# Quantised integers turned by a transposing DMA in place of TensorE transposes

**Profiler page.** How to read it: one execution, slowest core, us unless ns; L and a number is a source line. 1 busy time by engine, 2 the same in 40 slices (tenths; PEclk the granted TensorE clock), 3 DMA queues, 4 the chain that set the end, 5 groups by cost and what they waited for, 6 DMA issues and landing times.

```text
span 367.9 us, 5692 instructions
## 1 busy us (share of the span) xinstructions
PE 340.9 (93%) x2239; PEld 277.5 (75%) x2239; DVE 146.2 (40%) x316; ACT 90.9 (25%) x174; POOL 106.4 (29%) x104
## 2 busy tenths in 40 slices
PE   7499967958979999999999999999999999999994
PEld 7368435746868888888878887888888888888883
DVE  4222516567160427042614352334325431634063
ACT  1211017151231314032403140313032212221110
POOL 5400201178050207020802160216022502341144
PEclk9978799878999999999999999999999999999999
DMA  7999934300320032302231123123122311020103
GB/s 225 265 332 408 389 135 92 134 0 2 114 43 3 0 116 43 116 38 79 43 116 57 59 52 107 57 64 94 58 82 53 83 57 59 12 68 0 59 26 146
DMA packets 15471, 35.75 MB, mean 97 GB/s; under 512 B 2148, under 2 KB 2404, under 8 KB 15318
## 3 DMA queue, kind: packets, MB, share of 16 engines
q1 hardware_dynamic: 14674, 34.00, 29.1%
q0 software_dynamic: 384, 0.79, 0.8%
q10 hardware_dynamic: 388, 0.60, 0.6%
HBM read 23.84 MB, written 8.39 MB: 88 GB/s over the span
## 4 chain that ended last, share of the span: by engine, by line
PE 83%; DMA 4%; DVE 4%; issue 3%; ACT 2%; SPq 2%; POOL 1%; POOLq 0%; DVEq 0%; ACTq 0%
PE pY L925 16%; PE pY L927 15%; PE pY L926 15%; PE acc L973 14%; DMA a_raw<-in_A_dram 2%; PE pT L957 2%; PE pG L901 2%; PE pG L902 2%; PE pY L945 2%; PE acc L790 2%; PE pY L837 1%; DMA lora_r<-bb_lo 1%; PE acc L925 1%; PE pH L913 1%; PE pG L790 1%
## 5 line engine op out<-in xcount | busy, mean ns | idle before, releaser
L925 PE MATMUL pY<-wb_hi,x1h 128*128 128x512 f32 x240 | 99.1, 413 | 4.1 <-DVE wb_lo L687 3.7
L927 PE MATMUL pY<-wb_hi,x1h 128*128 128x512 f32 x240 | 95.2, 397 | 0.0
L926 PE MATMUL pY<-wb_lo,x1h 128*128 128x512 f32 x240 | 94.9, 395 | 0.0
L350 POOL TENSOR_TENSOR x1h<-xr,x1h 128x512 fp32r<-128x512 f32 x32 | 40.8, 1296 | 115.7 <-ACT x1h L479 115.7
L357 POOL TENSOR_TENSOR xr<-scaled,xr 128x512 f32<-128x512 f32 x28 | 35.7, 1285 | 106.3 <-DVE scaled L729 106.3
L925 PEld LDWEIGHTS pY<-wb_hi,x1h 128*128 128x128 f32 x240 | 45.9, 191 | 13.6 <-issue 4.2
L706 DVE TENSOR_REDUCE mag<-pY 128x1 f32<-128x512 f32 x30 | 20.7, 690 | 85.5 <-PE pY L945 85.5
L927 PEld LDWEIGHTS pY<-wb_hi,x1h 128*128 128x128 f32 x240 | 45.7, 191 | 10.3
L926 PEld LDWEIGHTS pY<-wb_lo,x1h 128*128 128x128 f32 x240 | 45.9, 191 | 7.8
L973 PE MATMUL acc<-a_t,w_t 128*128 128x256 bf16 x448 | 51.3, 273 | 0.0
L973 PEld LDWEIGHTS acc<-a_t,w_t 128*128 128x128 bf16 x448 | 42.7, 98 | 8.0 <-issue 3.3
(11 more groups left out here) (162 smaller groups left out, 356.1 us busy)
## 6 DMA issues: line engine op xcount, KB each, us to landing
xr<-in_x_dram SPq DMA_DIRECT2D x16, 512.0 KB, 4.0
out_dram<-xr SPq DMA_DIRECT2D x15, 512.0 KB, 3.1
w_t<-in_W_dram SPq DMA_DIRECT2D x8, 512.0 KB, 19.0
wb_raw<-in_Wb_dram SPq DMA_DIRECT2D x8, 512.0 KB, 13.5
xst<-in_x_dram SPq DMA_DIRECT2D x6, 512.0 KB, 15.2
lora_r<-b SPq DMA_DIRECT2D x24, 64.0 KB, 2.3
r<-ub SPq DMA_DIRECT2D x21, 64.0 KB, 2.3
w_raw<-in_W_dram SPq DMA_DIRECT2D x1, 1024.0 KB, 7.7
```

The lines of the kernel that those rows point to most:

```text
L350: nc.gpsimd.tensor_tensor(x1h[:, t % 3, ks, 1, :], xr[(t // 2) % 3][:, t % 2, ks, :], x1h[:, t % 3, ks, 0, :].bitcast(F32), ALU.subtract). ...
L925: nc.tensor.matmul(y_bank(t, half)[:, :], hi, wb_hi[:, k, cols], start=(k == 0), stop=False)
L926: nc.tensor.matmul(y_bank(t, half)[:, :], hi, wb_lo[:, k, cols], start=False, stop=False)
L927: nc.tensor.matmul(y_bank(t, half)[:, :], lo, wb_hi[:, k, cols], start=False, stop=False)
```

**Starting point.**

| | us |
|---|---|
| median of 3 runs (lowest, highest) | 369.68 (368.49, 371.29) |
| the profiled execution: its own time | 369.62 |
| its span | 367.9 |
| TensorE matmuls (PE), busy | 340.9 (93%) |
| VectorE (DVE) | 146.2 (40%) |
| GpSimd (POOL) | 106.4 (29%) |
| ScalarE (ACT) | 90.9 (25%) |
| TensorE's transposes of the integers (L957), waiting for the integers (ACT a_bf L506), all of it between 85 and 125 us | 3.6, in 2 waits, longest 2.0 |

**Computes.**

```python
def second_layer(x):
    y = x @ base_weight.T + base_bias                    # 1024 x 1024
    y = y + (x @ A[ids].T) @ B[ids].T                    # rank 16, one adapter for each batch
    mag = max(abs(y), axis=-1)                           # for each token
    a_s = where(mag == 0, 1.0, mag / 127)
    a = clip(round(y / a_s), -128, 127).astype(int8)
    acc = a.astype(int32) @ weight.astype(int32).T       # 1024 x 1024, int8 weight
    return x + acc * a_s * weight_scale.T
x = x + first_layer(x)                                   # low-rank adapters and experts
x = second_layer(x)
```

**Modification.** The eight transposes and the copy out of pT go. After ScalarE has made both halves of a tile's integers, its queue issues one DMA from `a_bf` to `a_t` with `transpose=True`. TensorE keeps the transpose that spreads the scales, and ScalarE its copy of them. Those who waited for the copy wait for the DMA's semaphore; the next tile's integers wait until the DMA has read `a_bf`.

```diff
--- before.py
+++ after.py
@@ -175,7 +175,7 @@
         y_done = sem("y_done")
         mag_ready, mag1_ready, scale_ready, inv_ready = sem("mag_ready"), sem("mag1_ready"), sem("scale_ready"), sem("inv_ready")
         quant_ready, abf_ready = sem("quant_ready"), sem("abf_ready")
-        at_done, at_copied, bc_done, as_copied = sem("at_done"), sem("at_copied"), sem("bc_done"), sem("as_copied")
+        a_turned, bc_done, as_copied = sem("a_turned"), sem("bc_done"), sem("as_copied")
         w8_done, scaled_ready, out_ready = sem("w8_done"), sem("scaled_ready"), sem("out_ready")
 
         def wait_from(engine, semaphore, count):
@@ -488,18 +488,20 @@
                 wait_from(act, y_done, 4 * (b - 1))
                 nc.scalar.copy(ht[:, b % 2, :], pH[:, 0:2 * P]).then_inc(h_cast, 1)
 
-            def copy_at(t):
+            def copy_scale(t):
                 b, j = divmod(t, 2)
                 act.wait_ge(bc_done, t + 1)
                 wait_from(act, scaled_ready, 4 * (b - 1))
                 nc.scalar.copy(as_s[:, b % 2, j, :], pH[:, 2 * P:3 * P]).then_inc(as_copied, 1)
-                act.wait_ge(at_done, t + 1)
+
+            def turn_a(t):
+                b, j = divmod(t, 2)
+                act.wait_ge(abf_ready, 2 * t + 2)
                 wait_from(act, w8_done, 4 * (b - 1))
-                nc.scalar.copy(a_t[:, b % 2, :, j * P:(j + 1) * P], pT_bf.rearrange("p (k n) -> p k n", k=KC)
-                               ).then_inc(at_copied, 1)
+                act.dma_start(a_t[:, b % 2, :, j * P:(j + 1) * P], a_bf[:, :], transpose=True).then_inc(a_turned, 16)
 
             def integer_of(t):
-                wait_from(act, at_done, t)
+                wait_from(act, a_turned, 16 * t)
                 for half in range(2):
                     act.wait_ge(quant_ready, 2 * t + half + 1)
                     cols = slice(half * HALF, (half + 1) * HALF)
@@ -524,11 +526,12 @@
             for b in range(NB):
                 t = 2 * b
                 if b >= 1:
-                    copy_at(t - 1)
+                    copy_scale(t - 1)
                 if b < LAST:
                     read_even(b + 1)
                 integer_of(t)
-                copy_at(t)
+                turn_a(t)
+                copy_scale(t)
                 if b < LAST:
                     factor_of_c(b + 1)
                     high_of_c(b + 1)
@@ -537,7 +540,8 @@
                     cast_h(b + 1)
                     high_of_batch(b + 1)
                 integer_of(t + 1)
-            copy_at(NT - 1)
+                turn_a(t + 1)
+            copy_scale(NT - 1)
 
         @block.vector
         def _(dve):
@@ -945,17 +949,11 @@
                 nc.tensor.matmul(y_bank(t, half)[:, :], ht[:, b % 2, j * P:(j + 1) * P], lora_r[:, half * HALF:(half + 1) * HALF],
                                  start=False, stop=True).then_inc(y_done, 1)
 
-            def transpose_a(t):
+            def spread_scale(t):
                 pe.wait_ge(scale_ready, t + 1)
+                wait_from(pe, as_copied, t)
                 pe.wait_ge(ht_ready, (t + 1) // 2 + 1 if t + 1 < NT else NB)
                 nc.tensor.transpose(pH[:, 2 * P:3 * P], a_scale[:, t:t + 1].to_broadcast([P, P]), ident[:, :]).then_inc(bc_done, 1)
-                pe.wait_ge(abf_ready, 2 * t + 2)
-                wait_from(pe, at_copied, t)
-                if t == 0:
-                    pe.wait_ge(q_ready, 2)
-                for k in range(KC):
-                    last = nc.tensor.transpose(pT_bf[:, k * P:(k + 1) * P], a_bf[:, k * P:(k + 1) * P], ident_bf[:, :])
-                last.then_inc(at_done, 1)
 
             def by_w8(b, mp):
                 n = acc_use(b, mp)
@@ -964,7 +962,7 @@
                 else:
                     pe.wait_ge(scaled_ready, n - 1)
                 if mp == 0:
-                    pe.wait_ge(at_copied, 2 * b + 2)
+                    pe.wait_ge(a_turned, 16 * (2 * b + 2))
                     if b == 0:
                         pe.wait_ge(w8_conv, KC)
                 for m2 in range(2):
@@ -1001,7 +999,7 @@
                 bank_free(t, 0)
                 product(t, 0, range(0, 2))
                 if b >= 1:
-                    transpose_a(t - 1)
+                    spread_scale(t - 1)
                 else:
                     turn_q()
                 product(t, 0, range(2, 4))
@@ -1021,7 +1019,7 @@
                     by_w8(b - 1, 1)
                 bank_free(t + 1, 0)
                 product(t + 1, 0, range(0, 2))
-                transpose_a(t)
+                spread_scale(t)
                 product(t + 1, 0, range(2, 4))
                 if b < LAST:
                     low_rank(b + 1)
@@ -1054,16 +1052,16 @@
                                                 a_t[:, LAST % 2, k, j * P:(j + 1) * P], start=(k == 0), stop=(k == KC - 1))
                 last.then_inc(w8_done, 1)
 
-            pe.wait_ge(at_copied, NT - 1)
+            pe.wait_ge(a_turned, 16 * (NT - 1))
             pe.wait_ge(x1_made, 4 * NB)
             by_w8_tail(0, 0, pG[0])
             by_w8_tail(0, 1, pG[1])
             pe.wait_ge(scaled_ready, 4 * LAST)
             by_w8_tail(0, 2, acc[0])
             by_w8_tail(0, 3, acc[1])
-            transpose_a(NT - 1)
+            spread_scale(NT - 1)
             pe.wait_ge(quant_ready, 2 * NT)
-            pe.wait_ge(at_copied, NT)
+            pe.wait_ge(a_turned, 16 * NT)
             by_w8_tail(1, 0, pY[0])
             by_w8_tail(1, 1, pY[1])
             pe.wait_ge(scaled_ready, 4 * LAST + 2)
```

**Forecast.** The prediction took TensorE to bound the kernel (busy 93% of the span); 6.8 + 2.8 + 0.4 = 10.0 us off 369.7 us gave about 360 us, plus 0.5 us for contention: 360.5 us, range 357.5 to 369 us.

**After the run.** Run time went down by 3.7%.

The changed kernel takes 355.48 us (median; 354.29 to 355.91), against 369.35 us for the kernel before (368.49 to 371.29). The ratio is 0.963, with a 95% interval of 0.959 to 0.967. The profiled execution took 355.62 us and has a span of 353.9 us, 14.0 us less than before.

What follows compares the result with a forecast made beforehand.

Steps and rivals of the forecast that it cites:

- the transfer is hidden in full batches: Odd tile of a full batch: a transfer estimated at 5 us fits in the 11.3 us before the product that reads it.
- The transposes of fifteen tiles: TensorE's chain, tiles ahead of the last: removing eight transposes per tile takes off 15 x 0.45 = 6.8 us.
- 2.8 of the 3.6 us: First two tiles: of TensorE's 3.6 us waiting for the integers, 2.8 us was counted as gained.
- The last tile: Kernel's end: 5.4 us from integers to product, nothing to hide behind; a 5 us transfer gains 0.4 us.
- contention with the loads: Whole kernel: 0.5 us put back onto the forecast time for transfers contending with the loads.
- rounding: Forecast sum: 10.0 us off 369.7 us was taken as about 360 us before 0.5 us was put back.
- The way to the other side: All batches and last tile: a 16 us transposing transfer overruns by 43.5 us, giving 403 us; slower by over 1%: 0.17.

**Why the kernel became faster, and why the forecast fell short.**

The kernel is as long as TensorE's stream, and the change took three things out of that stream and put nothing in. From the first place that the change touches to the end, the two traces differ by 13.2 us: 7.5 us are the eight transposes in fifteen tiles, 3.9 us two early waits for the integers with TensorE's restart behind them, and 1.8 us the last tile's step. The main cause is the transposes' own time: with eight transposes of a constant put back in each tile, and no wait, the kernel took 362.66 us instead of 355.48 us, and the stretch of thirteen full tiles was 232.88 us, as in the kernel before (232.89), instead of 226.38 us.

The mechanism was forecast rightly for all tiles but the last: TensorE bounds the kernel, the transposes are on its path, and the transfer is hidden in full batches. For the last tile it was wrong. Four terms of the sum were off, all to the same side, and no one of them alone would have put the time below the range:

- The transposes of fifteen tiles were put at 15 x 0.45 = 6.8 us, from their pieces on the chain. They were worth 0.50 us each, 7.5 us, since the product behind them also started slower. Short by 0.7 us.
- The forecast counted 2.8 of the 3.6 us that TensorE waited for the integers in the first two tiles, as something behind might make it wait instead. Nothing did. With the wait alone put back, the kernel took 359.61 us, and the stretch of these two tiles grew by 4.41 us. In the kernels before and after, that stretch differs by 4.93 us; less 2 x 0.50 us for the transposes, 3.9 us are left: the waits of 3.6 us and 0.3 us of slower transposes right behind them. Short by 1.1 us.
- The last tile, by the forecast, has nothing to hide behind: it was to gain 5.4 us, from the integers to their old consumer, less a transfer of 5 us, that is 0.4 us. This is the step that failed most, and it failed twice. The transfer lands 3.1 us after its issue; the 5 us was an estimate, put above the plain transfers of 64 and 512 KB (2.3 and 4.0 us) by an allowance that no run supports. And 5.4 - 3.1 would have been a gain of 2.3 us, which didn't come either: the transfer lands at about 345.1 us, while TensorE is busy with the batch's first tile until 345.5 us. So the latency is hidden here too, and what was gained is the whole step of 0.46 us of transposes, 1.02 us of copy and the hand-overs, 1.8 us. With that tile alone turned the old way, the stretch from the last batch's first product to the end was 13.76 us, against 12.02 us. Short by 1.4 us.
- The forecast gave back 0.5 us for contention with the loads, and rounding took another 0.3 us. With eight transposes of a constant put back and the transfers left in, the stretch of thirteen full tiles took 232.88 us, against 232.89 us in the kernel before, which has no transfer there, and behind the start-up TensorE waited for no transfer. Short by 0.8 us.

From the forecast 9.2 us to the 13.2 us seen, these make up the difference. The last 0.8 us of the 14.0 us between the two spans lie ahead of anything that was changed, and are taken for start-up scatter.

The way to the other side that the forecast named, a transposing transfer of 16 us, was not near (its sum, 369.7 - 9.6 + 43.5, is 403.6 us, not 403). The Trainium skill's page "VectorE: DVE Perf Modes", section "The three transpose paths", gives 1309 ns for a 128x128 bf16 transpose by DMA and 390 ns on TensorE; eight of the former in a row would be 10.5 us, an estimate from that page. The trace does not agree with that sum: all eight blocks landed in 3.0 us (the median of sixteen transfers). Nor was the DMA path slower here for the kernel, since its latency lay beside TensorE's work and the transposes' 0.5 us lay in it.

That ScalarE lost 16 us of work did not matter, and its queue got some 20 us of DMA issues in return. With a copy of the same size put back on ScalarE behind every transfer, the kernel took 355.23 us.

**What to carry to other kernels.**

Where one engine bounds the kernel, as TensorE does here, moving a small step off it to a transfer pays by the step's full spacing (here 0.50 us a tile), as long as the transfer's latency is shorter than the work that lies between producer and consumer in that engine's order; work that out at each place, the last tile included, by when the bounding engine is free and not only by when the old consumer began. A step in the middle of the stream can also carry a wait for its producer, and the consumer that stands ten microseconds later need not inherit it: look at the waits of the first tiles. Here a discount on a wait of the busiest engine was wrong: before taking one off, look in the trace for what would hold up the work behind it.

**What the runs showed of the hardware.**

- A DMA that turns 128x1024 bf16 (256 KB) from SBUF to SBUF held ScalarE's queue for 1.25 us and landed after 3.0 us (medians of sixteen; the longest hold was 1.88 us), between plain transfers of 64 KB (2.3 us) and 512 KB (4.0 us). That fits the section "X-Bar Transpose (TRN2)" of the Trainium skill's page "Advanced Engine Details and Errata", by which transposing transfers are as fast as plain ones, as far as latency goes.
- On the DMA engines it costs more. Each transfer is (17,284 - 388) / 16 = 1,056 packets, and the share of ScalarE's queue rose from 0.6% to 7.3% of the engines' span: 6.7% of 353.9 us, spread over 16 transfers, is 1.5 us of all sixteen engines for each transfer, or 5.6 us for 1 MB. The queue of the plain loads and stores took 30.3% for 34.00 MB, 3.2 us for 1 MB. Here DMA had room: from 122 to 340 us its engines were busy for 0.30 of the time, against 0.21 before.
- The first two transfers landed after 6.7 and 4.6 us, the later fourteen in 3.0 to 3.1 us, save one in 3.4 us. When the first was issued, at 91.5 us, two plain loads of 512 KB were on their way; these took 5.0 and 6.7 us, against 4.4 and 5.9 us in the kernel before. In the four experiments the first transfer took 5.7 to 8.2 us and the slower of these loads 5.6 to 8.2 us. That the two slow each other would fit, but is not shown.
- The median of the sixteen 512 KB loads into xr was 4.0 us with and without the transfers in the two kernels compared, but 4.2 to 4.5 us in the four experiments, which also turn their tiles by DMA. What makes this difference is open; it lay off TensorE's path.
